# A wait in the middle of each burst of sixteen indirect transfers, and slot assignment behind the state-space operations

## The chip, the cores and the metric

The kernel runs on one core of a Trainium2 chip, in one launch. The metric is the device time in microseconds of that core: the median of three runs, beside one profiled execution with its trace. The engines are TensorE (PE; its weight loads have a row of their own, PEld), VectorE (DVE), ScalarE (ACT), GpSimd (POOL) and SyncE (SP), which issues DMAs.

## The reference

Four sequences of 1024 tokens with 64 channels go through one layer of three parts.

```python
h = tok(x)                            # retention, no softmax
h = h + ssm(layernorm(h))             # state-space scan over the 1024 tokens
h = h + moe(layernorm(h))             # the two best of 16 experts

# tok: q, k, v = x @ Wq + bq, x @ Wk + bk, x @ Wv + bv
#      y = ((d_gamma * (q @ k.T)) @ v) @ Wo + bo ; PReLU(y)
# ssm: A = exp(-softplus(delta)) ; u = (1 - A) * B * x_proj
#      s[t] = A[t] * s[t-1] + u[t] ; y = (C * s) @ Wy + by
# moe: top 2 of softmax(x @ gate_w + gate_b), renormalised
#      sum of weight * ((silu(x @ w1[e]) * (x @ w2[e])) @ w3[e])
```

## The kernel before, in words

The 4096 tokens are cut into four units of 1024 (two sequences, half of their length each). Each unit is eight tiles of 128 tokens (UT = 8). A written-out order of beats drives all engines: one loop over beats `m` stands in each engine's program, and a table `BEAT` says how many beats after its unit's attention (`unit_end(u)` = 16u + 17) each step of a unit is due. Two columns give the beat for units 0 to 2 and for unit 3. Within one beat the order is that of the loops in the engine's program. So attention of one unit, the state-space part of the unit before and the routing of the one before that are interleaved on in-order engines.

Units 0, 1 and 2 (parts r = 0, 1, 2) are routed: a token's row goes only through its two experts. Unit 3 is dense: its tokens go through all 16 experts, weighted. The steps of a routed unit that the change and the prediction touch are these:

- `count` (PE) counts the tokens per expert; `place` (VectorE, 5 instructions, L1265 to L1270) turns the counts into first slots; `give_slots` (`slots`, 3 instructions, L1276 to L1279) writes each token's two slot numbers; `spread` (2 instructions, L1285 and L1288) finds who owns each of 16 shared blocks.
- `owner_rows` (PE, L926) turns the owners into a row; `owners` (VectorE, L1294, L1295) makes integers of it. SP reads these and loads the owners' weights into `w12_shared` (`load_weights`, L483); in SP's queue `load_slots` (L468) of other groups stands before and behind them.
- `scatter(u)` (GpSimd, L565) writes the unit's rows into `slots_dram[r]`, 16 indirect DMAs of 128 rows of 256 bytes (32 KB), one per tile and choice, in a burst. SP's `load_slots` waits for all 16 before it reads them back in slot order.
- Groups of four slot blocks then go through hidden layer, silu and result (`hidden` L981, `silus` L688, `gated` L1306, `result` L998); ScalarE issues the stores of the results (L697).
- `gather(u)` (GpSimd, L575) fetches the results back with 16 indirect DMAs; eight count on one semaphore, eight on the next, and `combine` (L1353 to L1355) adds four tiles for each.

GpSimd's order is fixed: scatters of units 0, 1, 2, then gathers 0, 1, 2 (`POOL_ORDER`). The other work of the stretch is the state-space chain of the next unit on VectorE and PE: `product_x` (PE L852), `ssm_xs` (L1195), `product_b`, `ssm_bx` (L1201), `product_c`, two `ssm_scan` (L1210, they wait for ScalarE's `keep`), `ssm_read` (L1216), `ssm_out` (PE L881) and `residual` (L1221); and attention: `scores` (PE L811), `mix` (VectorE L1161), `pv` (PE L825). Unit 3's dense experts (L1031, L1043) come last.

Of the kernel before, what the change touches and what calls it, by code (L numbers as in the profile page):

```python
# [19 lines left out]
LAST = UNITS - 1  # L20
# [3 lines left out]
UT = BH * CW // P  # L24
# [7 lines left out]
ROUTED_UNITS = (0, 1, 2)  # L32
# [14 lines left out]
def part_and_group(n):  # L47
# [13 lines left out]
COMBINES = UT // LAST_TILES  # L61
# [13 lines left out]
    "relu": (1, 1), "sq1": (2, 2), "std1": (2, 4), "tanh_table": (6, 4), "turned": (4, 4), "tanh": (14, 6),  # L75
    "keep": (15, 11), "half": (21, 21), "sqrt_table": (14, 15), "sq2": (18, 18), "std2": (18, 18), "h": (20, 21),
    "center1": (2, 2), "turn": (5, 6), "d": (7, 7), "x": (8, 8), "b": (10, 12), "c": (12, 14), "out": (15, 16),
    "center2": (16, 17), "turn_h": (21, 19), "count": (24, 21), "owner_row": (28, 14), "prelu": (0, 0),
# [3 lines left out]
    "slots": (26, 24), "spread": (26, 27), "owners": (31, 35), "weights": (24, 22), "dispatch": (4, 22),  # L82
}

ROUTING = ("count", "owner_row", "place", "slots", "spread", "owners")
# [53 lines left out]
def unit_end(u):  # L139
    return UB * (u + 1) - 2 + PV_LAG  # L140


def due(name, m):

    units = ROUTED_UNITS if name in ROUTING else (DENSE_UNIT,) if name in DENSE_WORK else range(UNITS)
    return [u for u in units if m - unit_end(u) == BEAT[name][u == LAST]]

# [54 lines left out]
def build_layer(nc, xT, dgT, wqk, vecs, wssm, wgate, rows, wvo, wy, w12, w3, out):  # L202
    with ExitStack() as ctx:
# [60 lines left out]
        logits = sb("logits", [P, UT, NE])  # L264
# [250 lines left out]
        def _(pool):  # L515
# [42 lines left out]
            def scatter(u):  # L558
                r = part_of(u)
                pool.wait_ge(zeroed, 16 * PARTS)  # L560
                pool.wait_ge(norm_done[1], u + 1)
                pool.wait_ge(slot_done, r + 1)
                for i in range(UT):
                    for k in range(2):
                        pool.indirect_dma_start(  # L565
                            out=slots_dram[r], out_offset=bass.IndirectOffsetOnAxis(ap=slot_i[:, r, k, i:i + 1], axis=0),
                            in_=n2[:, u % 2, i, :], in_offset=None).then_inc(scattered[r], 16)

            def gather(u):
                r = part_of(u)  # L570
                for i in range(RES_BUFS):
                    pool.wait_ge(stored[i], 16 * ((r + 1) * GROUPS // 2 // RES_BUFS))
                for i in range(UT):
                    for k in range(2):
                        pool.indirect_dma_start(  # L575
                            out=back_v[:, r, i, k, :], out_offset=None, in_=results_dram[r],
                            in_offset=bass.IndirectOffsetOnAxis(ap=slot_i[:, r, k, i:i + 1], axis=0)
                        ).then_inc(gathered[r * COMBINES + i // LAST_TILES], 16)
# [558 lines left out]
        def _(dve):  # L1137
# [120 lines left out]
            def place(u):  # L1258

                n = UT * NE
                dve.wait_ge(count_done, part_of(u) + 1)
                ranks = count_bank(u)[:, 0:n].rearrange("p (i e) -> p i e", e=NE)
                link(dve.tensor_scalar(n_int[:, :], count_bank(u)[:, n:n + NE], 1.0, float(P - 1), ALU.max, ALU.add))  # L1265
                link(dve.tensor_scalar(n_int[:, :], n_int[:, :], -P, None, ALU.bitwise_and))
                link(dve.tensor_tensor_scan(first_slot[:, 1:NE], ones16[:, 1:NE], n_int[:, 0:NE - 1], 0.0, ALU.mult, ALU.add))
                link(dve.scalar_tensor_tensor(out=slot[:, :, :], in0=ranks, scalar=float(P),
                                              in1=first_slot[:, :].unsqueeze(1).broadcast_to(full), op0=ALU.is_ge, op1=ALU.mult))
                dve.scalar_tensor_tensor(out=slot[:, :, :], in0=ranks, scalar=-float(P), in1=slot[:, :, :],  # L1270
                                         op0=ALU.add, op1=ALU.add).then_inc(count_read, 1)
# [10 lines left out]
            def spread(u):  # L1282

                r = part_of(u)
                link(dve.tensor_tensor(is_past[:, :], first_slot[0:SHARED, :], block_at[:, :], ALU.is_le))  # L1285
                if r >= 1:
                    dve.wait_ge(owner_row, r)
                dve.tensor_reduce(owner_col[:, :], is_past[:, :], AX_X, ALU.add).then_inc(spread_done, 1)  # L1288
# [81 lines left out]
            for m in range(BEATS):  # L1370
# [7 lines left out]
                if m == GATE_W_BEAT:  # L1378
                    dve.wait_ge(cg_done, 1)
                    dve.tensor_copy(gate_w[:, :], side[:, 0, 0:2 * NE]).then_inc(gate_w_done, 1)  # L1380
                for u in due("place", m):
                    place(u)
                for u in due("slots", m):
                    give_slots(u)
                for u in due("spread", m):
                    spread(u)
                for u in due("owners", m):
                    owners(u)
                for u in due("weights", m):
# [28 lines left out]
                    ssm_read(u)  # L1418
                for u in due("residual", m):
                    residual(u)  # L1420
                for n, piece in expert_pieces_at(m):
                    expert_piece(n, piece)

# [44 lines left out]
```

## Time and profile before

| | |
|---|---|
| runs (us) | 354.47, 355.6, 357.7; median 355.6 |
| profiled execution | 352.18 us, span 350.4 us |
| busy: PE, VectorE, ScalarE, GpSimd | 265.0, 162.2, 123.9, 104.3 us |
| idle before GpSimd's scatters, waiting for slot numbers | 91.2 us in 3 waits |
| idle before GpSimd's gathers, waiting for stored results | 56.4 us in 3 waits |

All rows of the trace are from the one profiled execution, in us from its span's start. A row of the timeline has start, length, engine, line, operation, what is written from what, shapes and count; in square brackets stands the engine's idle time just before and what ended it ("remote" and "another core or an unknown queue": the profile can't say; "issue": it waited for nothing that the profile shows). A row of a stretch has its bounds and length, then for PE, PEld, VectorE, ScalarE and GpSimd the busy us and, in brackets, the number of instructions, then granted PE clock, DMA share and GB/s. A row of waits has who waited, for whom, then us in total, times, longest.

### The profile page before, as it was taken

What the parts mean: (1) busy time and instruction counts of PE and PEld (TensorE: products, weight loads), DVE (VectorE), ACT (ScalarE), POOL (GpSimd) and SP (SyncE); (2) the same over time, 40 slices, a digit from 0 to 9 for tenths busy, and PEclk for the clock granted to TensorE, in tenths of its full rate; (3) what the DMA queues carried; (4) which work ended last, traced back from release to release, by engine and by line L of the source; (5) the groups of instructions that cost most, each with busy time, mean ns of one, the idle gap of its engine ahead of it and who ended that gap; (6) DMA issues with size and microseconds to landing.
All of it is one profiled execution on the core that took longest, in us unless ns stands there. A gap on an engine that the chain in (4) does not pass through costs nothing.

```text
span 350.4 us, 4584 instructions
## 1 busy us (share of the span) xinstructions
PE 265.0 (76%) x1585; PEld 158.2 (45%) x1585; DVE 162.2 (46%) x291; ACT 123.9 (35%) x286; POOL 104.3 (30%) x126
## 2 busy tenths in 40 slices
PE   8999999989469665169794796389646974089995
PEld 6533333324223234047563685278535732066663
DVE  1535768889168660344720661015123461254663
ACT  3121753851347220957413551033201220024442
POOL 4008000007720575000773027700771057400000
PEclk9999999998969968565867698559955699569999
DMA  7999400000114014202040462133211221000100
GB/s 232 376 386 227 99 2 2 0 2 22 59 51 109 18 33 125 68 0 61 20 110 22 120 143 69 26 78 80 57 28 39 45 60 26 19 22 11 25 22 15
DMA packets 45286, 25.48 MB, mean 73 GB/s; under 512 B 32528, under 2 KB 40912, under 8 KB 45264
## 3 DMA queue, kind: packets, MB, share of 16 engines
q1 hardware_dynamic: 29488, 18.81, 19.5%
q10 hardware_dynamic: 12704, 3.23, 4.2%
q0 software_dynamic: 3072, 3.15, 3.5%
q8 instruction: 13, 0.21, 0.3%
q14 instruction: 9, 0.07, 0.1%
HBM read 16.27 MB, written 8.91 MB: 72 GB/s over the span
## 4 chain that ended last, share of the span: by engine, by line
PE 48%; issue 18%; another core or an unknown queue 13%; DVE 11%; ACT 9%; ACTq 0%; DVEq 0%; POOL 0%; POOLq 0%
PE ring L1031 9%; PE ring L981 8%; PE turn L998 7%; PE side L1043 4%; PE acc L825 4%; PE ring L811 4%; ACT squares L617 3%; PE side L852 3%; PE side L784 2%; DVE act L1306 1%; PE side L1018 1%; DVE mixed L1161 1%; DVE state L1210 1%; PE acc L942 1%
## 5 line engine op out<-in xcount | busy, mean ns | idle before, releaser
L565 POOL DMA_INDIRECT slots<-n,slot_i x48 | 47.9, 999 | 104.9 <-DVE slot_i L1279 91.2
L575 POOL DMA_INDIRECT back_v<-results,slot_i x48 | 45.4, 946 | 70.1 <-DMA results<-res 56.4
L688 ACT ACTIVATE silu<-ring 128x512 f32<-128x512 f32 x56 | 33.1, 597 | 88.7 <-remote 44.4
L1306 DVE TENSOR_TENSOR act<-ring,silu 128x512 f32<-128x512 f32 x56 | 37.6, 687 | 46.6 <-ACT silu L688 39.2
L1161 DVE TENSOR_TENSOR mixed<-ring,dg 128x1024 f32<-128x1024 f32 x32 | 38.7, 1219 | 18.0 <-remote 9.6
L981 PE MATMUL ring<-slots_t,w_shared 64*128 64x128 f32 x192 | 23.9, 339 | 22.7 <-issue 22.0
L825 PE MATMUL acc<-mixed,v 128*64 128x512 f32 x128 | 34.7, 640 | 6.5 <-DVE mixed L1161 6.5
L1031 PE MATMUL ring<-nT,w_sb 64*128 64x256 f32 x128 | 23.3, 442 | 16.6 <-DVE act L1306 16.1
L998 PE MATMUL turn<-w_sb,act 128*128 128x64 f32 (+1 forms) x192 | 31.6, 330 | 5.1 <-issue 5.1
L811 PE MATMUL ring<-kq 64*128 64x512 f32 x128 | 34.7, 650 | 0.0
L998 PEld LDWEIGHTS turn<-w_sb,act 128*128 128x128 f32 x192 | 30.6, 244 | 8.7 <-issue 8.0
L981 PEld LDWEIGHTS ring<-slots_t,w_shared 64*128 64x128 f32 x192 | 19.3, 231 | 28.2 <-issue 28.2
L1327 DVE TENSOR_TENSOR dg<-side,nT 128x512 f32<-128x512 f32 x12 | 8.3, 692 | 40.0 <-remote 24.4
L852 PE MATMUL side<-nT,wssm_sb 64*128 64x512 f32 x64 | 20.0, 705 | 4.8 <-DVE drive L1201 3.4
L1031 PEld LDWEIGHTS ring<-nT,w_sb 64*128 64x128 f32 x128 | 11.7, 202 | 23.8 <-issue 20.3
L981 PE MATMUL ring<-slots_t,w_sb 64*128 64x128 f32 x192 | 16.2, 321 | 7.7 <-DVE act L1306 7.7
L694 ACT ACTIVATE res<-turn 128x512 f32<-128x512 f32 x12 | 7.2, 596 | 40.1 <-remote 22.1
L1031 PE MATMUL ring<-dg,w_sb 64*128 64x256 f32 x128 | 21.1, 408 | 0.0
L811 PEld LDWEIGHTS ring<-kq 64*128 64x128 f32 x128 | 11.9, 199 | 17.1 <-issue 15.2
L825 PEld LDWEIGHTS acc<-mixed,v 128*64 128x64 f32 x128 | 7.4, 139 | 27.1 <-DVE mixed L1161 15.3
L981 PEld LDWEIGHTS ring<-slots_t,w_sb 64*128 64x128 f32 x192 | 14.2, 224 | 10.4 <-issue 10.1
L1043 PE MATMUL side<-act,w_sb 128*64 128x256 f32 x128 | 17.6, 397 | 0.0
(165 smaller groups left out, 320.5 us busy)
## 6 DMA issues: line engine op xcount, KB each, us to landing
dg<-dgT SPq DMA_DIRECT2D x8, 512.0 KB, 8.1
slots<-zeros SPq DMA_DIRECT2D x3, 1024.0 KB, 11.9
w_shared<-w SPq DMA_DIRECT2D x48, 64.0 KB, 2.1
slots<-slots SPq DMA_DIRECT2D x12, 256.0 KB
results<-res ACTq DMA_DIRECT2D x12, 256.0 KB
w_sb<-w SPq DMA_DIRECT2D x2, 1024.0 KB, 14.6
xs<-xT SPq DMA_DIRECT2D x4, 256.0 KB, 7.2
out<-h SPq DMA_DIRECT2D x16, 64.0 KB
```

What stands on the lines that cost most here:

```text
L565: pool.indirect_dma_start(out=slots_dram[r], out_offset=bass.IndirectOffsetOnAxis(ap=slot_i[:, r, k, i:i + 1], axis=0), in_=n2[:, u % 2, i ...
L575: pool.indirect_dma_start(out=back_v[:, r, i, k, :], out_offset=None, in_=results_dram[r], in_offset=bass.IndirectOffsetOnAxis(ap=slot_i[: ...
L688: s.activation(silu[:, n % 2], hidden_banks(n)[:, :, 0:PAIRS * P], ACT.Silu).then_inc(silu_done, 1)
L811: mm = pe.matmul(ring[:, 2 * (step % 2) + b, :], kq[rows_b(b), hh, 0, j * P:(j + 1) * P], kq[rows_b(b), hh, 1, th * CW:(th + 1) * CW], sta ...
L825: mm = pe.matmul(acc[rows_b(b), :], v[:, u // 2, j, b, :], mixed[:, step % MIX_BUFS, b, :], start=j == 0, stop=j == JT - 1)
L852: mm = pe.matmul(side[:, b, :], wssm_sb[rows_b(b), col:col + CH], nT[rows_b(b), :], start=True, stop=True)
L981: mm = pe.matmul(hidden_banks(p)[:, b, c:c + P], w[:, part * HID:(part + 1) * HID], slots_t[rows_b(b), n // 2 % 2, n % 2 * PAIRS + q, :], ...
L998: mm = pe.matmul(result_bank[:, (n % 2 * GB + k) * D:(n % 2 * GB + k + 1) * D], act[:, p % ACT_BUFS, k % 2, k // 2 * P:(k // 2 + 1) * P], ...
L1031: mm = pe.matmul(hidden_banks(p)[:, b, part * PAIRS * P:(part + 1) * PAIRS * P], w12_sb[rows_b(b), e, part * HID:(part + 1) * HID], x, sta ...
L1043: mm = pe.matmul(sum_bank[rows_b(b), :], w3_sb[:, e * D:(e + 1) * D], act[:, p % ACT_BUFS, b, :], start=e == 0, stop=e == NE - 1)
L1161: dve.tensor_tensor(mixed[:, step % MIX_BUFS], ring[:, r:r + 2, :], dg[:, u % 2, j, :].unsqueeze(1).broadcast_to([P, BH, CW]), ALU.mult).t ...
L1306: dve.tensor_tensor(act[:, n % ACT_BUFS], hidden_banks(n)[:, :, PAIRS * P:2 * PAIRS * P], silu[:, n % 2], ALU.mult).then_inc(act_done, 1)
```

## The change

In each of the six bursts GpSimd waits after the first eight transfers until all eight have landed, then issues the other eight. On VectorE `place`, `slots` and `spread` move from the head of a beat to behind the state-space operations of that beat. Routing steps take the second column of `BEAT` for unit 2, the last routed one: it keeps its beats, while units 0 and 1 have `place` one beat later, `slots`, `spread`, `owner_row` and `owners` two beats later. `count` stays.

```diff
-    "center2": (16, 17), "turn_h": (21, 19), "count": (24, 21), "owner_row": (28, 14), "prelu": (0, 0),
+    "center2": (16, 17), "turn_h": (21, 19), "count": (24, 24), "owner_row": (30, 28), "prelu": (0, 0),
...
-    "logits": (19, 18), "mark0": (19, 19), "one0": (22, 19), "mark1": (22, 20), "one1": (22, 21), "place": (26, 24),
-    "slots": (26, 24), "spread": (26, 27), "owners": (31, 35), "weights": (24, 22), "dispatch": (4, 22),
+    "logits": (19, 18), "mark0": (19, 19), "one0": (22, 19), "mark1": (22, 20), "one1": (22, 21), "place": (27, 26),
+    "slots": (28, 26), "spread": (28, 26), "owners": (33, 31), "weights": (24, 22), "dispatch": (4, 22),
...
-    return [u for u in units if m - unit_end(u) == BEAT[name][u == LAST]]
+    last = ROUTED_UNITS[-1] if name in ROUTING else LAST
+    return [u for u in units if m - unit_end(u) == BEAT[name][u == last]]
...
                 for i in range(UT):
+                    if i == UT // 2:
+                        pool.wait_ge(scattered[r], 16 * UT)
                     for k in range(2):
                         pool.indirect_dma_start(
...
                 for i in range(UT):
+                    if i == UT // 2:
+                        pool.wait_ge(gathered[r * COMBINES], 16 * UT)
                     for k in range(2):
                         pool.indirect_dma_start(
...
-                for u in due("place", m):
-                    place(u)
-                for u in due("slots", m):
-                    give_slots(u)
-                for u in due("spread", m):
-                    spread(u)
                 for u in due("owners", m):
                     owners(u)
...
                 for u in due("residual", m):
                     residual(u)
+                for u in due("place", m):
+                    place(u)
+                for u in due("slots", m):
+                    give_slots(u)
+                for u in due("spread", m):
+                    spread(u)
```

## Rows read from the trace of the kernel before

**Rows 1.** The page: busy totals, and the last chain's shares by engine.
```profile
PE 265.0 (76%) x1585; PEld 158.2 (45%) x1585; DVE 162.2 (46%) x291; ACT 123.9 (35%) x286; POOL 104.3 (30%) x126
...
PE 48%; issue 18%; another core or an unknown queue 13%; DVE 11%; ACT 9%; ACTq 0%; DVEq 0%; POOL 0%; POOLq 0%
```

**Rows 2.** The list of waits: us in total, times, longest.
```profile
ACT silu L688 <- remote: 44.4, 6, 9.8
```

**Rows 3.** The chain that ended last, in order of time: start, us, what.
```profile
250.54 7.49 issue
...
295.51 9.02 another core or an unknown queue
```

**Rows 4.** Timeline of GpSimd: first, eighth, sixteenth scatter; last of the fourth burst.
```profile
78.64 1.17 POOL L565 DMA_INDIRECT slots<-n,slot_i  x1 [44.01 <-DVE slot_i L1279]
...
87.71 0.95 POOL L565 DMA_INDIRECT slots<-n,slot_i  x1 [0.30 <-issue]
...
97.80 0.96 POOL L565 DMA_INDIRECT slots<-n,slot_i  x1 [0.30 <-issue]
...
226.10 0.94 POOL L575 DMA_INDIRECT back_v<-results,slot_i  x1 [0.30 <-issue]
```

**Rows 5.** Timeline of PE, VectorE and ScalarE inside the first burst.
```profile
87.83 1.99 PE L811 MATMUL ring<-kq 64*128 64x512 f32 x8
...
97.10 1.23 DVE L1161 TENSOR_TENSOR mixed<-ring,dg 128x1024 f32<-128x1024 f32 x1 [8.45 <-remote]
...
101.50 0.22 ACT L617 ACTIVATE squares<-turn 128x64 f32<-128x64 f32 x1 [6.22 <-remote]
```

**Rows 6.** Busy times by stretch, from each burst's first issue to PE's standstill.
```profile
78.64:91.91 13.27, 12.63 (x52) 5.42 (x52) 9.37 (x11) 2.41 (x8) 10.22 (x11) 0.87 0.12 39
116.64:134.20 17.56, 12.70 (x73) 7.16 (x74) 8.50 (x10) 4.58 (x6) 13.59 (x14) 0.81 0.16 47
166.83:184.50 17.67, 15.06 (x87) 10.42 (x83) 7.95 (x10) 4.66 (x7) 13.70 (x14) 0.71 0.27 70
207.28:212.76 5.48, 4.63 (x55) 4.01 (x51) 2.05 (x5) 1.79 (x3) 4.26 (x5) 1.00 0.74 171
244.50:250.54 6.04, 6.04 (x64) 5.24 (x63) 1.93 (x4) 1.79 (x3) 4.72 (x5) 1.00 0.30 67
283.36:293.35 9.99, 7.71 (x52) 4.26 (x52) 4.77 (x9) 1.19 (x2) 7.56 (x8) 1.00 0.16 36
```

**Rows 7.** Busy times by stretch, PE's standstills in the three gather bursts.
```profile
212.76:230.00 17.24, 7.18 (x31) 5.10 (x30) 0.69 (x1) 1.20 (x3) 10.93 (x12) 0.60 0.12 25
250.54:258.03 7.49, 0.00 (x1) 0.03 (x1) 1.44 (x3) 0.60 (x1) 5.66 (x6) 0.72 0.12 27
...
293.35:307.50 14.15, 0.00 (x0) 0.03 (x1) 3.57 (x7) 1.19 (x2) 7.55 (x8) 0.67 0.10 21
```

**Rows 8.** Timeline of PE behind the fourth burst.
```profile
229.96 0.81 PE L981 MATMUL ring<-slots_t,w_shared 64*128 64x128 f32 x4 [0.35 <-issue]
```

**Rows 9.** The page's DMA issues: tiles, queue, count, KB each, us to landing.
```profile
w_shared<-w SPq DMA_DIRECT2D x48, 64.0 KB, 2.1
```

**Rows 10.** Timeline of VectorE and PE around place, slots and spread.
```profile
75.37 0.17 DVE L1265 TENSOR_SCALAR n_int<-turn 128x16 int32<-128x16 f32 x1
...
77.85 0.16 DVE L1288 TENSOR_REDUCE owner_col<-is_past 16x1 f32<-16x16 f32 x1
77.94 1.28 DVE L1201 SCALAR_TENSOR_TENSOR drive<-side,vec,drive 128x1024 f32<-128x1024 f32 x1
...
121.64 2.34 DVE L1210 TENSOR_TENSOR_SCAN state<-keep,drive 128x512 f32<-128x512 f32 x2 [3.17 <-issue]
...
163.49 1.91 PE L852 MATMUL side<-nT,wssm_sb 64*128 64x512 f32 x4
...
166.25 1.28 DVE L1195 SCALAR_TENSOR_TENSOR drive<-side,vec,drive 128x1024 f32<-128x1024 f32 x1
...
167.59 1.13 PE L852 MATMUL side<-nT,wssm_sb 64*128 64x512 f32 x4 [0.28 <-DVE drive L1195]
```

## The prediction

> **What bounds the kernel now.** I read the totals first. TensorE (PE) is busy 76% of the span, but the shares of the chain that ended last give PE only 48%; 13% of the chain, some 45 us, is waiting for a releaser the profile can't name, and 18% more is "issue" [rows 1]. The list of waits puts the largest unnamed one on ScalarE's silu: 44.4 us in 6 waits, though all it needs is a finished PE matmul [rows 2]. In the chain in order of time such pieces lie inside GpSimd's bursts of indirect transfers; two stand here [rows 3]. A burst is 16 transfers, one each 1.26 us (0.96 us of work, 0.30 us idle), some 20 us long, and its cadence hardly moves whatever the others do [rows 4].
>
> So I looked at what the other engines do in the first burst, which starts at 78.64 us. PE's score matmuls end at 89.8 us; VectorE's mix needs nothing but these, yet starts at 97.10 us, after 8.45 us of idle time. ScalarE's squares wait in the same way until 101.50 us, while the burst's last issue ended at 98.76 us [rows 4, 5]. PE had done the work; the others heard of it late. The busy times by stretch then show when this begins. From the start of a burst to the point where PE stands still or creeps, PE gets through 52, 73, 87, 55, 64 and 52 matmuls, in 13.3, 17.6, 17.7, 5.5, 6.0 and 10.0 us [rows 6]. The count varies far less than the time does: PE seems to have a **reserve of about 55 matmuls per burst**, after which it creeps (31 matmuls in 17.24 us in the fourth burst) or waits for engines that have not heard of its work (14.15 us in the sixth) [rows 7]. Normal speed returns at 229.96 us, 2.9 us after the fourth burst's last issue ended at 227.04 us [rows 4, 8]. The reserve is my reading of the counts; no row names the cause. By it the bound of the second half of the kernel is the bursts, not PE.
>
> **The wait in the middle of a burst.** What is queued behind it on GpSimd is the second eight transfers, then the next burst. For the scatters nobody is near: each next burst waits for VectorE or for stored results anyway. The gathers' second eight are what a combine and the end of the stage wait for. The trace gives no landing for an indirect transfer, so its price needs bounds. Below: if the eighth has landed when the ninth would start, the wait costs nothing and does nothing. Nearest row: the weight loads, 64 KB each, land 2.1 us after their issue starts [rows 9]; an indirect transfer is half that size. Counted from the start of the eighth issue, the ninth is issued 0.85 us later than now (2.1 less 1.26). Counted from that issue's end, 1.8 us later (0.96 + 2.1 less 1.26). I take 0.85 us per burst, the row as it stands, and keep 0 and 1.8 for the range.
>
> What it buys is quiet time. Full recovery took 2.9 us after an issue's end, against the 0.30 us of a normal gap. An added 0.85 to 1.8 us gives back, if the reserve refills in proportion, 0.29 to 0.62 of it. I take 0.4, in the lower half as I took the lower pause: 22 matmuls per burst. At the rate at which PE worked before it stood still [rows 6], these are worth 2.2, 2.1 and 4.2 us in the gathers (22/55 of 5.48, 22/64 of 6.04, 22/52 of 9.99), 8.5 us together, and 5.6, 5.3 and 4.5 us in the scatters (22/52 of 13.27, 22/73 of 17.56, 22/87 of 17.67), 15.4 together. The gathers' I count whole, since the chain runs through their waits [rows 3]. Of the scatters' I count half, 7.7 us, as PE also waits there for VectorE and ScalarE. **Gain: 16.2 us.** Cost: the blocked state ends 0.85 us later, 2.6 us for three gathers and, by half, 1.3 us for three scatters.
>
> The Trainium skill has a price for the same thing: "DMA: Bandwidth & Descriptors", section "Anatomy of one DMA", puts a fixed cost of about 2.0 us on a transfer issued by GpSimd, which no row here shows. Counted from the issue's end that would be an estimate of 1.7 us more pause, 0.59 of the reserve and a sum near -14 us instead of mine.
>
> **Place, slots, spread behind the state-space operations.** For units 0 and 1 the ten VectorE instructions of these three take 2.6 us (75.37 to 78.01) and stand ahead of the second state-space product [rows 10]. They move behind that product (1.28 us), a mix (1.23 us [rows 5]) and two scans (2.34 us): slot numbers come some 5 us later, and in unit 1 up to 3.2 us more, as its scans sit behind an idle wait of 3.17 us [rows 10]. VectorE's work is the same; what stood ahead of the chain's product now stands ahead of its read, so I cost the chain at nothing; the cover is that PE has attention work either way, and without it the change of order is worth up to the 2.6 us, as a gain. GpSimd absorbs the later start: it idles far longer before each scatter (44.01 us before the first [rows 4]). The rows of the first two scatters are loaded only when the loads ahead of them and PE's turns allow; a scatter that moves by 5 to 8 us keeps its reserve and its length, but falls on other PE work: nothing, give or take 5 us.
>
> PE's owner row for these units moves by two beats past one product of the next unit; SP's weight loads wait for owners and move by two beats, and the loads of slots queued behind them in SP move too. The cover is PE's attention work, which goes ahead of the first use; without it the price is one mix and one product, some 2.5 us.
>
> For unit 2 the beats stay but the order in beat 75 turns: unit 3's first product (1.28 us) now goes first. It needs PE's product, which ends at 165.4 us (163.49 + 1.91), so it starts 0.8 us earlier than the 166.25 of now, and the routing runs from about 166.7 to 169.4 us. PE's owner row waits for its end, and in PE's queue unit 3's next product (at 167.59 now) stands behind that row [rows 10]. It starts near 169.7, so unit 3's chain is **2.1 us later**; I charge it in full.
>
> **Sum.** -16.2 + 2.6 + 1.3 + 2.1 = -10.2 us. The profiled execution took 352.18 us (span 350.4), the median of the runs is 355.6 us, 1% above it; I apply the difference to the median: **345.4 us**.
>
> **Rivals.** (1) *The reserve doesn't refill in so short a pause.* Slower: the bursts pause 0.85 to 1.8 us six times, 5 to 11 us, and unit 3's 2.1 us comes on top; a part of the scatters' pauses is hidden, and the later scatters may add a part of their 5 us: about +8 us, 363.6 us. It decides if the state needs its whole 2.9 us of quiet to end. For it: in the 0.30 us gaps of the fourth burst PE never gets free [rows 7]. Against: in the fifth burst PE came back at 258.03 us, the end of a wait of 7.49 us in which GpSimd issued six transfers and issued on [rows 3, 7], so the state can end inside a burst.
> The Trainium skill has a rule on this side: "DMA: Bandwidth & Descriptors", section "Rules for kernel authors", says to issue a DMA early and to wait on its semaphore late, so that its fixed cost is overlapped. By that rule this case holds; the waits that others have beside a burst are what it leaves aside.
> (2) *The pause refills everything.* Each half burst then has 55 matmuls, enough for the first and the last burst to run freely (52 in 13.3 and in 10.0 us). Gathers up to 5.5, 6.0 and 10.0 us, 21.5 together; scatters no more than some 25 us of stall, by half 12.5; less 6.0 of costs: -28 us, 327.6 us. Against it: the pause is a third to two thirds of the recovery.
> (3) *It does not do what it says:* the eighth has landed when the ninth is due, or the stall is only moved into the second half. Then unit 3's delay is left, and give or take the shifted scatters the time is 353 to 359 us, no change.
>
> **How the numbers follow.** A measurement of this kernel can tell about 1% from no change (its runs lie between 354.47 and 357.7 us). Forecast 0.44, its own range 340 to 352; rival 1 0.24; rival 2 0.13; rival 3 0.19. Faster by over 1% (below 352.0): the forecast less a little at its edge, and rival 2: 0.55. Within 1%: rival 3 and that edge, 0.21. Slower (above 359.2): 0.24. The range runs from 333, which leaves out the far half of rival 2, to 363, which leaves out the upper half of rival 1.
>
> **What would show it.** In the profile after: between the eighth and the ninth issue of every burst a gap of 1.1 to 2.1 us instead of 0.30; soon after it PE, SP and ScalarE back at full speed, and 70 to 80 matmuls per gather burst before PE's last standstill; fewer than 45 us of unnamed waits in the chain; in the last burst less than 14.15 us without matmuls. The first slot numbers come near 83 us, and unit 3's second product about 2 us later. I am wrong if the gap is there and PE creeps on through it (rival 1), if the gap stays at 0.30 us (rival 3), or if the later scatters fall on PE's busiest stretches and cost more than 5 us.

## The result and the profile after

The changed kernel takes 342.9 us by the median of ten runs (334.1 to 346.3), the kernel before 354.8 us beside it (353.0 to 357.7). The **ratio is 0.947, 95% interval 0.942 to 0.952**: faster by 5.3%, where the forecast was 2.9%. The changed kernel's runs spread much wider than those of before, and as a ratio with an interval takes only the runs near the fastest, here two, I give the medians beside it: 0.967, and 0.975 in a second measurement below. So the direction and the range (333 to 363 us) held; by the ratio the size was too small, by the medians (3.3% and 2.5%) it was near. The experiments show two terms of the sum that were too small, with opposite signs.

The profiled execution took 329.8 us, at the lower end of the spread. Page: busy totals and the last chain's shares, against [rows 1].

```profile
span 328.0 us, 4583 instructions
...
PE 265.3 (81%) x1585; PEld 155.4 (47%) x1585; DVE 162.1 (49%) x291; ACT 124.3 (38%) x286; POOL 104.2 (32%) x126
...
PE 56%; DVE 12%; issue 11%; ACT 9%; another core or an unknown queue 9%; DMA 1%; SPq 0%; DVEq 0%; ACTq 0%
```

PE's work is the same (265 us); the span around it is 22.4 us shorter. Of the chain, the unnamed releasers are 9% of 328 us, some 30 us instead of 45, and "issue" fell from 18% to 11%. The list of waits (us in total, times, longest), against [rows 2]:

```profile
ACT silu L693 <- remote: 25.4, 7, 6.6
...
PEld turn L931 <- DVE owner_col L1293: 11.3, 3, 5.5
...
PE turn L931 <- DVE owner_col L1293: 10.0, 3, 5.3
```

The unnamed wait of silu fell from 44.4 to 25.4 us. The last row is new in size: PE stands 10.0 us at the owner row. In the kernel before that row was this:

```profile
PE turn L926 <- DVE owner_col L1288: 1.4, 2, 0.7
```

GpSimd's timeline after, the eighth and ninth transfer of the first burst and of the sixth, against [rows 4]:

```profile
93.23 0.96 POOL L568 DMA_INDIRECT slots<-n,slot_i  x1 [0.30 <-issue]
95.62 0.96 POOL L568 DMA_INDIRECT slots<-n,slot_i  x1 [1.44 <-issue]
...
277.40 0.95 POOL L580 DMA_INDIRECT back_v<-results,slot_i  x1 [0.30 <-issue]
280.11 0.95 POOL L580 DMA_INDIRECT back_v<-results,slot_i  x1 [1.76 <-DMA back_v<-results,slot_i]
```

The wait works: GpSimd idles 1.44 to 2.00 us before the ninth transfer of the six bursts instead of 0.30, so 1.14 to 1.70 us more. What happens behind it is read from the stretches of the three gather bursts, cut at the ninth issue: bounds and length, then busy us and (in brackets) instructions of PE, PEld, VectorE, ScalarE, GpSimd, granted clock, DMA share, GB/s. The second halves of the kernel before:

```profile
217.37:227.04 9.67, 4.18 (x12) 2.98 (x12) 0.00 (x0) 0.00 (x0) 7.54 (x8) 0.50 0.13 27
...
254.50:264.17 9.67, 4.08 (x21) 2.99 (x21) 1.89 (x3) 0.60 (x1) 7.54 (x8) 0.50 0.13 28
...
293.36:303.04 9.68, 0.00 (x0) 0.00 (x0) 0.69 (x1) 0.60 (x1) 7.55 (x8) 0.75 0.13 27
```

And after:

```profile
215.61:225.31 9.70, 8.23 (x42) 6.88 (x42) 0.69 (x1) 1.69 (x3) 7.57 (x8) 0.50 0.36 79
...
248.50:258.21 9.71, 5.89 (x50) 4.94 (x48) 3.38 (x7) 1.62 (x3) 7.56 (x8) 0.84 0.24 52
...
280.11:289.85 9.74, 5.41 (x26) 3.70 (x28) 5.12 (x9) 1.79 (x3) 7.61 (x8) 0.65 0.18 39
```

GpSimd's eight transfers take the same 9.7 us. In that time PE now gets through 42, 50 and 26 matmuls instead of 12, 21 and none: 30, 29 and 26 more, where I had forecast 22. The standstill of 14.15 us in the sixth burst [rows 7] is now the last of these rows. The first two are the fifth burst's, where there was one standstill of 7.49 us:

```profile
248.19 2.08 PE L986 MATMUL ring<-slots_t,w_shared 64*128 64x128 f32 x16 [5.34 <-issue]
...
258.55 1.23 PE L1036 MATMUL ring<-nT,w_sb 64*128 64x256 f32 x4 [4.16 <-DVE act L1311]
...
284.44 1.23 PE L1036 MATMUL ring<-nT,w_sb 64*128 64x256 f32 x4 [4.78 <-issue]
```

The sixth burst's shrank by 9.4 us; my term gave that burst 4.2 us. In the fifth PE comes back inside the pause, at 248.19 us, and stands again from 254.39 us: one standstill became two, which together last no shorter.

### The profile page after: what moved, and what is told of

It is laid out like the page before. It is cut to its first block, busy times and chain, and to the rows that moved or that the text cites. A ratio compares the mean times of both kernels' runs of the same rounds, so it can differ in the third digit from the quotient of the medians.

```text
span 328.0 us, 4583 instructions
## 1 busy us (share of the span) xinstructions
PE 265.3 (81%) x1585; PEld 155.4 (47%) x1585; DVE 162.1 (49%) x291; ACT 124.3 (38%) x286; POOL 104.2 (32%) x126
## 4 chain that ended last, share of the span: by engine, by line
PE 56%; DVE 12%; issue 11%; ACT 9%; another core or an unknown queue 9%; DMA 1%; SPq 0%; DVEq 0%; ACTq 0%
PE ring L1036 11%; PE ring L986 7%; PE turn L1003 6%; PE acc L830 6%; PE side L857 5%; PE ring L816 5%; PE side L1048 4%; ACT squares L622 3%; PE side L789 2%; DVE state L1215 2%; DVE act L1311 2%; PE side L1023 2%; PE side L886 2%; ACT n L641 1%
## 5 line engine op out<-in xcount | busy, mean ns | idle before, releaser
L830 PE MATMUL acc<-mixed,v 128*64 128x512 f32 x128 | 36.6, 674 | 0.1
L816 PE MATMUL ring<-kq 64*128 64x512 f32 x128 | 33.6, 631 | 0.0
L1003 PEld LDWEIGHTS turn<-w_sb,act 128*128 128x128 f32 x192 | 28.3, 231 | 4.0 <-issue 2.0
L1003 PE MATMUL turn<-w_sb,act 128*128 128x64 f32 (+1 forms) x192 | 29.0, 315 | 0.0
L857 PE MATMUL side<-nT,wssm_sb 64*128 64x512 f32 x64 | 21.0, 737 | 7.4 <-ACT nT L649 5.7
L986 PE MATMUL ring<-slots_t,w_shared 64*128 64x128 f32 x192 | 18.2, 328 | 9.5 <-issue 9.0
L986 PE MATMUL ring<-slots_t,w_sb 64*128 64x128 f32 x192 | 21.9, 361 | 4.4 <-issue 4.1
L986 PEld LDWEIGHTS ring<-slots_t,w_sb 64*128 64x128 f32 x192 | 17.6, 251 | 8.9 <-issue 8.7
L986 PEld LDWEIGHTS ring<-slots_t,w_shared 64*128 64x128 f32 x192 | 15.4, 226 | 13.0 <-issue 13.0
L1048 PE MATMUL side<-act,w_sb 128*64 128x256 f32 x128 | 18.6, 414 | 0.0
```

The costliest lines, as they stand in the source:

```text
L816: mm = pe.matmul(ring[:, 2 * (step % 2) + b, :], kq[rows_b(b), hh, 0, j * P:(j + 1) * P], kq[rows_b(b), hh, 1, th * CW:(th + 1) * CW], sta ...
L830: mm = pe.matmul(acc[rows_b(b), :], v[:, u // 2, j, b, :], mixed[:, step % MIX_BUFS, b, :], start=j == 0, stop=j == JT - 1)
L857: mm = pe.matmul(side[:, b, :], wssm_sb[rows_b(b), col:col + CH], nT[rows_b(b), :], start=True, stop=True)
L986: mm = pe.matmul(hidden_banks(p)[:, b, c:c + P], w[:, part * HID:(part + 1) * HID], slots_t[rows_b(b), n // 2 % 2, n % 2 * PAIRS + q, :], ...
L1003: mm = pe.matmul(result_bank[:, (n % 2 * GB + k) * D:(n % 2 * GB + k + 1) * D], act[:, p % ACT_BUFS, k % 2, k // 2 * P:(k // 2 + 1) * P], ...
L1048: mm = pe.matmul(sum_bank[rows_b(b), :], w3_sb[:, e * D:(e + 1) * D], act[:, p % ACT_BUFS, b, :], start=e == 0, stop=e == NE - 1)
```

## The experiments

The theory: a burst's transfers use up a reserve of the other engines' progress, GpSimd's quiet time refills it, and that alone is the gain. Rivals: the gain comes from bursts and routing steps that moved onto other work; or it needs the landing, not the quiet time. Kernels that were measured together ran on the same chip, beside the kernel before. For each I give the ratio to the kernel before with its 95% interval, then the two medians.

### Which part carries the gain

**The waits alone** (`waits_only`), and each half of them:

```diff
                 for i in range(UT):
+                    if i == UT // 2:
+                        pool.wait_ge(scattered[r], 16 * UT)
...
                 for i in range(UT):
+                    if i == UT // 2:
+                        pool.wait_ge(gathered[r * COMBINES], 16 * UT)
```

> The kernel before with the six mid-burst waits alone; place, slots, spread and all beats stay. Quiet theory (the pause lets PE's reserve refill, and that is the whole gain): 326 to 342 us, at least as fast as the whole change (342.9 us median), because the 10.0 us that PE's owner row now waits for owners are not paid; a gap of 1.4 to 2 us between eighth and ninth issue, and 45 or more matmuls in the second half of the gather bursts. Moved-work theory (the gain comes from bursts and routing steps that fall on other work): 352 to 359 us. Rival 1 of the prediction (pauses only cost): 359 to 365 us.

Measured: **0.939 (0.932 to 0.947)**, 342.1 against 358.4 us. The waits alone are at least as good as the whole change (by the medians 0.955 against 0.967).

**The moves alone** (`move_only`: the changed kernel without those four lines).

```diff
-                    if i == UT // 2:
-                        pool.wait_ge(scattered[r], 16 * UT)
...
-                    if i == UT // 2:
-                        pool.wait_ge(gathered[r * COMBINES], 16 * UT)
```

> The changed kernel without the six waits: only the order and the beats of the routing steps differ from the kernel before. Quiet theory: 353 to 364 us, no gain, and up to 10 us lost to the owner row that waits in PE's queue (10.0 us in three waits in the changed kernel against 1.4 in two before) and to the later unit 3. Moved-work theory: 338 to 348 us, most of the gain.

Measured: **1.022 (1.016 to 1.028)**, 367.2 against 358.4 us. The rival of the moved work falls: the moves cost.

**The gathers' wait alone** (`gather_wait_only`).

```diff
+                    if i == UT // 2:
+                        pool.wait_ge(gathered[r * COMBINES], 16 * UT)
```

> The kernel before with the wait in the three gathers alone. Quiet theory: the second halves of the gather bursts carry 45 to 60 matmuls instead of 17, 23 and 0; most of the gain comes here, since the chain runs through the gathers' waits: 335 to 345 us. The prediction's own terms: 8.5 us gained less 2.6, so some 349 us. If the gathers' refill is not what counts: 352 to 358 us.

Measured: **0.961 (0.955 to 0.968)**, 346.5 against 358.4 us. The second halves of the gather bursts hold 27, 42 and 24 matmuls here, against 12, 21 and none: 15, 21 and 24 more.

**The scatters' wait alone** (`scatter_wait_only`).

```diff
+                    if i == UT // 2:
+                        pool.wait_ge(scattered[r], 16 * UT)
```

> The kernel before with the wait in the three scatters alone. Quiet theory with the prediction's half weight: 7.7 us gained less 1.3, so some 348 us. If PE has other waits in the scatters anyway (the second halves of the first two scatters of the changed kernel carry 16 and 40 matmuls against 24 and 56 before): 353 to 358 us, no gain. If the pause in a scatter only costs: 357 to 361 us.

Measured: **0.983 (0.977 to 0.989)**, 351.8 against 358.4 us. The two halves about add up: 3.9 and 1.7 are 5.6%, against 6.1% together.

**The changed kernel again** (`after_again`, no edit).

> The changed kernel once more, beside the others: 336 to 346 us. With the waits alone at 0.94 of the kernel before and the moves alone at 1.02, the sum of the parts would be 0.96; its earlier ratio was 0.947, medians 0.967.

Measured: 344.6 against 353.5 us by the medians (0.975), runs from 334.5 to 352.4.

### Quiet time or landing

**Other work in the place of the wait** (`quiet_work`; the three lines stand in the scatter's loop and in the gather's).

```diff
+        quiet = sb("quiet", [P, 16])
...
+                    if i == UT // 2:
+                        for _ in range(9):
+                            link(pool.memset(quiet[:, 0:16], 0.0))
```

> The kernel before with nine tiny writes of a spare tile on GpSimd (0.16 us each, about 1.5 us together) in the place of each mid-burst wait: GpSimd issues nothing for as long as in the wait, but doesn't wait for a landing. Quiet theory (what counts is that no transfer is issued): 338 to 348 us, as with the waits. Landing theory (what counts is that the transfers in flight have landed before the next is issued, or that GpSimd itself stands idle): 355 to 362 us, no gain, or less than a third of it.

Measured: **0.932 (0.923 to 0.941)**, 330.7 against 353.5 us, somewhat faster than I had given. GpSimd's timeline of this kernel in the sixth burst:

```profile
276.52 0.94 POOL L582 DMA_INDIRECT back_v<-results,slot_i  x1 [0.30 <-issue]
277.46 1.47 POOL L580 MEMSET quiet<- 128x16 f32 x9
279.21 0.95 POOL L582 DMA_INDIRECT back_v<-results,slot_i  x1 [0.27 <-issue]
```

GpSimd is busy here and waits for no landing; all that is left of the wait is 2.69 us from issue to issue instead of 1.25. The gain is as large. So it is the time without an issue that counts, and the landing theory falls.

**A longer pause** (`long_pause`: wait and the nine writes behind it, in both loops alike).

```diff
+                    if i == UT // 2:
+                        pool.wait_ge(scattered[r], 16 * UT)
+                        for _ in range(9):
+                            link(pool.memset(quiet[:, 0:16], 0.0))
```

> The kernel before with the mid-burst waits and, behind each, the nine tiny writes: pauses of about 3 us, as long as the recovery after a burst (2.9 us). If the pause of 1.4 to 2 us has refilled the reserve whole, 1.5 us more per burst only costs: 343 to 350 us. If it refills in proportion (the prediction's 0.4, or somewhat more), the longer pause gives the rest: 330 to 340 us.

Measured: **0.911 (0.903 to 0.920)**, 325.6 against 353.5 us. The single pause of the change had not refilled all; some 3 us more per burst in place of 1.5 give 8.9%, against 6.8% for `quiet_work` beside it: about a third more, which is less than in proportion.

**The same pause early in the burst** (`early_pause`, in both loops).

```diff
+                    if i == 1:
+                        for _ in range(9):
+                            link(pool.memset(quiet[:, 0:16], 0.0))
```

> The kernel before with the nine tiny writes (a pause of about 2 us in place of 0.30) behind the second transfer of each burst, not behind the eighth. Reserve with a ceiling: two transfers have hardly drained it, so the pause has little to give back and the standstills come as before, about 2 us later: 348 to 358 us. No ceiling, or simply a pause anywhere: 328 to 340 us, like the pause in the middle.

Measured: **0.984 (0.978 to 0.991)**, 350.3 against 354.3 us: a quarter of what the same pause gives behind the eighth transfer. PE's timeline in the sixth burst of this kernel, which begins at 285.65 us:

```profile
301.07 1.23 PE L1038 MATMUL ring<-nT,w_sb 64*128 64x256 f32 x4 [3.94 <-DVE act L1313]
...
310.90 1.22 PE L1038 MATMUL ring<-nT,w_sb 64*128 64x256 f32 x4 [5.19 <-DVE act L1313]
```

PE stands from 297.13 us on, 11.5 us into the burst (10.0 before), so the standstill came 1.5 us later, as long as the pause. It is broken up, as it wasn't before, but not avoided. This burst alone would say that a pause gives little back when little was used, a ceiling of the reserve. The whole bursts, first to last issue, don't bear that out as a rule. The first and the fourth burst with the early pause:

```profile
78.69:100.70 22.01, 13.81 (x64) 5.65 (x64) 13.61 (x20) 4.18 (x20) 17.01 (x25) 0.90 0.15 46
...
214.41:235.56 21.15, 14.27 (x116) 11.40 (x117) 2.71 (x4) 4.09 (x7) 16.15 (x25) 0.77 0.34 79
```

And with the same pause behind the eighth transfer (`quiet_work`):

```profile
79.09:100.68 21.59, 15.18 (x64) 6.35 (x64) 14.39 (x22) 6.96 (x41) 16.58 (x25) 0.84 0.19 56
...
196.29:217.45 21.16, 14.11 (x93) 10.27 (x89) 2.87 (x6) 3.58 (x6) 16.16 (x25) 0.66 0.40 86
```

The gather bursts hold 116, 123 and 76 matmuls with the early pause, against 93, 109 and 78 with the late one (79, 85 and 52 in the kernel before): in sum more, not fewer. It is ScalarE in the scatters that gets next to nothing from the early pause: 20, 6 and 8 instructions, against 41, 24 and 13 with the late one and 20, 6 and 7 before. In the profiles the early pause saves 7.0 us from the fourth burst's start to the end (136.1 against 143.1) and loses 7.1 us between the first and the fourth (135.7 against 128.6). So where the pause lies matters, in the scatters above all; that the reserve has a ceiling is not shown.

### More pauses, and many small ones

**A wait after every four transfers** (`waits_every4`).

```diff
+                    if i in (2, 4, 6):
+                        pool.wait_ge(scattered[r], 32 * i)
...
+                    if i in (2, 4, 6):
+                        pool.wait_ge(gathered[r * COMBINES + (i - 1) // LAST_TILES], 128 if i == 4 else 64)
```

> The kernel before with a wait for the landing after every four transfers: three pauses per burst instead of one, routing steps as before. Quiet theory: PE needs some 50 matmuls in five us, which is less than its reserve, so it never runs out; the unnamed waits inside the bursts nearly vanish, each burst is 2 to 3 us longer; 325 to 340 us, at or below the 342 us of one pause. If one pause already gives all there is to have and further ones only cost: 346 to 352 us.

Measured: **0.839 (0.832 to 0.846)**, 297.8 against 353.5 us, better than either kernel of the case and far better than the 325 to 340 us that I had given. Three rows of its six bursts, first to last issue (the first, the fourth, the sum):

```profile
79.35:103.00 23.65, 20.39 (x93) 8.05 (x93) 19.61 (x36) 10.84 (x50) 15.54 (x16) 0.93 0.20 62
...
189.30:213.22 23.92, 22.90 (x249) 20.04 (x249) 8.38 (x13) 10.10 (x18) 15.13 (x16) 0.98 0.53 119
...
sum 146.76, PE 111.92 PEld 75.51 DVE 76.92 ACT 58.31 POOL 92.97; mean PE 18.65 PEld 12.59 DVE 12.82 ACT 9.72 POOL 15.49
```

The same row for the kernel before, whose stretches were cut in the same way:

```profile
sum 120.78, PE 70.19 PEld 45.06 DVE 39.39 ACT 19.99 POOL 93.31; mean PE 11.70 PEld 7.51 DVE 6.57 ACT 3.33 POOL 15.55
```

The bursts are 26 us longer together, and in them PE works 42 us more, VectorE 38 and ScalarE 38. The fourth burst, where PE got through 55 matmuls and then crept [rows 6, 7], now holds 249 in 23.92 us with PE busy for 22.90.

Two things come with it. The mean granted clock of the profiled execution is 0.912, against 0.828 in the kernel before, and PE's 1585 matmuls take 246.3 us instead of 265.0. So up to 19 of the 56 us can be PE working faster, not standing less; no run here parts the two. (In the changed kernel PE's work is 265.3 us at 0.842, so its gain has no such share.) And the fifth and sixth bursts start 0.30 and 0.41 us after the one before them: GpSimd hardly waits for results there, and the length of the bursts begins to count.

**Two tiny writes behind every transfer, no wait** (`spread_quiet`).

```diff
                     for k in range(2):
+                        if 2 * i + k:
+                            link(pool.memset(quiet[:, 0:16], 0.0))
+                            link(pool.memset(quiet[:, 0:16], 0.0))
```

> The kernel before with two tiny writes of a spare tile behind every transfer (0.16 us each) and no wait: the same sum of quiet time per burst as with three pauses or more, but in fifteen short gaps. If it is the mean rate of the transfers that counts (the reserve drains with each transfer and refills with any quiet time): 295 to 310 us, as with three pauses. If a gap has to be long to be worth anything (the 0.30 us between two transfers give nothing): 345 to 362 us.

Measured: **0.847 (0.842 to 0.852)**, 307.4 against 356.5 us. Its timeline in the last burst:

```profile
247.91 0.95 POOL L582 DMA_INDIRECT back_v<-results,slot_i  x1 [0.27 <-POOL quiet L581]
248.87 0.13 POOL L580 MEMSET quiet<- 128x16 f32 x1
249.05 0.11 POOL L581 MEMSET quiet<- 128x16 f32 x1
249.43 0.95 POOL L582 DMA_INDIRECT back_v<-results,slot_i  x1 [0.27 <-POOL quiet L581]
```

No gap is long here. A transfer every 1.52 us instead of every 1.25 does as much as three pauses of 1.4 us or more. A gap need not be long; what these have in common is the mean rate of the transfers.

**One tiny write** (`spread_quiet1`).

```diff
+                        if 2 * i + k:
+                            link(pool.memset(quiet[:, 0:16], 0.0))
```

> The kernel before with one tiny write of a spare tile behind every transfer instead of two. Two lengthened the period of the transfers from 1.26 to 1.54 us (4.2 us per burst) and gave 0.847; one should lengthen it by less, to some 1.35 us. Rate theory (what counts is the sum of quiet time): 1.3 to 2 us more per burst, as much as one mid-burst pause, 325 to 345 us. If a threshold of the rate or of the gap lies between: within 1.5% of before. If any gap beyond 0.30 us does it all: 300 to 312 us.

Measured: **0.939 (0.932 to 0.946)**, 335.6 against 354.3 us, at a transfer every 1.35 us.

```profile
278.62 0.95 POOL L580 DMA_INDIRECT back_v<-results,slot_i  x1 [0.27 <-issue]
279.57 0.13 POOL L579 MEMSET quiet<- 128x16 f32 x1
279.97 0.95 POOL L580 DMA_INDIRECT back_v<-results,slot_i  x1 [0.27 <-issue]
```

Fifteen times 0.10 us is 1.5 us of quiet per burst, as in one pause, and the gain is that of one pause too.

**After every two** (`waits_every2`).

```diff
+                    if i >= 1:
+                        pool.wait_ge(scattered[r], 32 * i)
...
+                    if i >= 1:
+                        pool.wait_ge(gathered[r * COMBINES + (i - 1) // LAST_TILES], 32 * (i - (i - 1) // LAST_TILES * LAST_TILES))
```

> The kernel before with a wait for the landing after every two transfers: seven pauses per burst, each burst some 8 us longer than before. Quiet theory: one pause per burst gave 0.939, three gave 0.839; the long standstills inside the bursts are nearly gone with three, so little is left to win, and the gathers' own length begins to count: 288 to 300 us. If the gain goes on in proportion to the pauses: below 285 us. If the longer bursts now set the end: 300 to 315 us.

Measured: **0.852 (0.848 to 0.856)**, 304.2 against 356.5 us: the third case, the longer bursts. The shares of the chain that ended last:

```profile
DMA 30%; PE 22%; issue 18%; POOL 15%; DVE 8%; ACT 5%; POOLq 0%; SPq 0%; DVEq 0%; ACTq 0%
```

The landings of transfers, none of the chain with three pauses, are 30% of it here.

**After every one** (`waits_each`).

```diff
+                        if 2 * i + k:
+                            pool.wait_ge(scattered[r], 16 * (2 * i + k))
...
+                        if 2 * i + k:
+                            n_before = (2 * i + k - 1) % UT + 1
+                            pool.wait_ge(gathered[r * COMBINES + (2 * i + k - 1) // UT], 16 * n_before)
```

> The kernel before with a wait for the landing after every transfer: fifteen pauses per burst, each burst some 18 us longer, 38 instead of 20. Quiet theory: no standstill of PE is left inside bursts, but slots and results come up to 18 us later at each of the six bursts and PE waits for slots instead, with a name: 300 to 325 us, slower than three pauses. If the standstills still cost most: below 290 us.

Measured: **1.007 (1.002 to 1.011)**, 359.2 against 356.5 us. Here the waits have names again:

```profile
ACT silu L693 <- PE ring L1036: 89.6, 32, 16.0
POOL back_v L580 <- DMA back_v<-results,slot_i: 84.2, 45, 2.9
POOL slots L567 <- DMA slots<-n,slot_i: 74.9, 45, 3.3
```

The shares of its last chain:

```profile
DMA 49%; PE 20%; issue 15%; DVE 7%; ACT 5%; POOL 2%; POOLq 0%; DVEq 0%; ACTq 0%
```

The bursts now last 39 to 46 us each and follow one another almost without a break (at most 3.31 us), and the landings are 49% of the last chain: the bursts' own length sets the end. I had given 300 to 325 us: too little for the longer bursts. Put together, by the quiet time added per burst (us, read from the gaps or from how much longer the bursts are): 1.5 early 0.984, 1.1 to 1.7 in mid-burst or spread over fifteen gaps 0.93 to 0.94, 2.7 to 3.4 in one pause 0.911, 3.4 to 5.4 in three pauses or fifteen gaps 0.84 to 0.85, 9 to 15 0.852, 19 to 26 1.007. They were measured on several chips, each against the kernel before on its own. The best tried has some 4 us more, a fifth of the burst; between 5 and 9 us nothing was tried.

### What the moves cost

**The order alone** (`order_only`: place, slots, spread behind `residual` on VectorE, the old beats).

```diff
-                for u in due("place", m):
-                    place(u)
...
                 for u in due("residual", m):
                     residual(u)
+                for u in due("place", m):
+                    place(u)
+                for u in due("slots", m):
+                    give_slots(u)
+                for u in due("spread", m):
+                    spread(u)
```

> The kernel before with place, slots and spread behind the state-space operations of their beat, in the old beats and without waits. The moves together cost 2.2%. If it is the order (scatters later, unit 3's chain later): 1.5 to 2.5% slower, 359 to 363 us against 354 of before. If it is the two beats later (PE's owner row with its 10.0 us of waits): within 1% of before.

Measured: **1.009 (1.004 to 1.014)**, 360.8 against 356.5 us. That is within the 1% of the second case: the order alone is the smaller part of the cost.

**The moves alone again, and with PE's owner row later** (`move_only_again`; `move_owner_later`):

```diff
-    "center2": (16, 17), "turn_h": (21, 19), "count": (24, 24), "owner_row": (30, 28), "prelu": (0, 0),
+    "center2": (16, 17), "turn_h": (21, 19), "count": (24, 24), "owner_row": (32, 28), "prelu": (0, 0),
```

> The moves alone once more, beside the other: 361 to 369 us, 1.02 of the kernel before.

Measured: **1.031 (1.026 to 1.036)**, 368.6 against 357.7 us.

> The moves without the six waits, with PE's owner row of units 0 and 1 two more beats later (32 instead of 30), so that PE gets to it when the owners are there. If PE's standing at the owner row (9.7 us in three waits, some 7.5 of it in units 0 and 1) carries the cost of the moves: 355 to 359 us, near the kernel before plus the 0.9% of the order. If the later scatters carry it: 362 to 368 us, as with the moves alone.

Measured: **1.014 (1.010 to 1.017)**, 362.5 against 357.7 us. The row of PE's wait, with the moves alone and then with the later owner row:

```profile
PE turn L927 <- DVE owner_col L1289: 9.8, 3, 5.3
```

```profile
PE turn L927 <- DVE owner_col L1289: 0.8, 1, 0.8
```

Of the 3.1% on that chip 1.7% went with the 9.0 us of waits at the owner row; the rest, 1.4%, is near the 0.9% of the order. So PE's standing there is the larger part of the moves' cost. The times that I had given were too low for this chip, where the kernel before takes 357.7 us: 362.5 us lies in the range of the other case, and only the ratios beside each other tell the two apart.

**The changed kernel with waits every four** (`after_every4`).

```diff
-                    if i == UT // 2:
-                        pool.wait_ge(scattered[r], 16 * UT)
+                    if i in (2, 4, 6):
+                        pool.wait_ge(scattered[r], 32 * i)
...
-                    if i == UT // 2:
-                        pool.wait_ge(gathered[r * COMBINES], 16 * UT)
+                    if i in (2, 4, 6):
+                        pool.wait_ge(gathered[r * COMBINES + (i - 1) // LAST_TILES], 128 if i == 4 else 64)
```

> The changed kernel with a wait after every four transfers instead of every eight. The moves alone cost 2.2%, the three waits alone gave 0.839. If the moves' cost is their own (PE's owner row waits up to 5 us in units 0 and 1): 302 to 312 us, 0.85 to 0.87. If it came only from scatters that fell on other PE work in the blocked state: 294 to 302 us, as without the moves.

Measured: **0.846 (0.841 to 0.852)**, 300.6 against 354.3 us. Beside 0.839 (0.832 to 0.846) without the moves, on another chip, the intervals meet: whether the moves still cost anything here isn't settled.

## Why the prediction missed the size

**The reserve.** What the experiments bear out is that transfers in close order use up the other engines' progress, and that time without an issue gives it back. That it is a number of matmuls with a ceiling is not borne out (`early_pause`). With three pauses the fourth burst has no standstill left; in the six bursts together PE is still without work for 35 of 147 us, against 51 of 121 before. The pause came where it was forecast, eighth to ninth, and in the range given (0 to 1.8 us more), but at 1.14 to 1.70 us instead of the 0.85 I took.

**The step that failed is the worth of the gathers' refill: 8.5 us, less 2.6 of cost.** Alone, the gathers' waits measure 3.9% (3.2 to 4.5), 13.7 us of 355, or 11.9 us by the medians, not 5.9. The count of matmuls was about right: 15, 21 and 24 more in `gather_wait_only`, where I had 22 in each. (My 0.4 of the reserve is at the lower end of what my own proportion makes of the changed kernel's pause, 0.39 to 0.59, 1.14 and 1.70 over 2.9.) What failed is the price of a matmul. I priced the 22 at the rate at which PE works while it is free, 5.48 us for 55 in the fourth burst, 0.10 us each, and 0.13 us in the mean of the three bursts. But what the pause saves is time in the blocked state, where PE took 17.24 us for 31 [rows 7], 0.56 us each, or did none at all in 14.15 us. By the runs the price lies between: 13.7 us and the 4.3 us by which the three gathers' pauses were longer there, over 60 matmuls, are 0.30 us each (0.27 by the medians). The blocked rate would be too high, since 15 to 30 matmuls at 0.56 us are 8 to 17 us in the fourth burst alone, and from its start to the fifth's the profiles show 3.3 us less with the gathers' waits alone and 4.4 us less with the whole change. In the sixth burst the standstill shrank by 9.4 us in the changed kernel, against 4.2 forecast; with the gathers' waits alone it is 5.95 us and a second of 1.89, so 6.3 us less. Why the price is what it is within these bounds stays open.

**The scatters**, counted by half, gave 7.7 less 1.3, 6.4 us; measured 1.7% (1.1 to 2.3), 6.0 us. The number held, but it has the same free price in it, and ScalarE's part in the scatters (`early_pause`) stood in no term. That it came out is luck as far as the runs show.

**The moves** were charged with 2.1 us, for unit 3 alone. Measured 2.2% (1.6 to 2.8) and 3.1% (2.6 to 3.6), 8 to 11 us of 355. Unit 3's part was near: its second product on PE starts 5.66 us after its first (162.08 and 167.74), 4.10 before [rows 10], 1.6 us later against 2.1. What failed here is "nothing" for the owner row in units 0 and 1. I named PE's attention work as the cover and 2.5 us as the price without it; but the owner row stands ahead of that work in PE's queue, and PE came to it 2.48 and 5.31 us before VectorE had the owners. Unit 1's is this row after:

```profile
126.02 0.21 PE L931 MATMUL turn<-ident,owner_col 16*1 16x16 f32 x2 [5.31 <-DVE owner_col L1293]
```

I had looked at what VectorE and GpSimd would find later and not at PE's queue in those units.

**So the two errors partly cancel:** 21.5 us from the waits (6.1% of 355) less 8 to 11 from the moves is 10 to 14 us, and I had 10.2. (The waits are 16 us by the medians.) The changed kernel itself saves 9 to 12 us by the medians of its two measurements, 19 by the ratio of 0.947. That my sum is near the medians is luck: it charged too little for the gathers' refill and too little for the moves. What the changed kernel's wide spread comes from wasn't tried.

**The rivals.** No refill (363.6 us) and no effect (353 to 359) are out by the rows of PE behind the pause. The full refill (327.6 us) is out for this change, since a longer pause gave more; with three pauses PE no longer runs out in the fourth burst, and the gain, 57 us (16.1% of 355), is twice that rival's 28, though that is more pauses than the rival spoke of and has a faster clock in it. The rule of "DMA: Bandwidth & Descriptors", "Rules for kernel authors" in the Trainium skill, to wait on a DMA late, spoke against the change; here one early wait per burst gave 6.1%. The rule's price shows with more of them: seven per burst (0.852) gave no more than three (0.839), and fifteen lost all of it (1.007). The section "Anatomy of one DMA" of that page of the Trainium skill gave an estimate of 1.7 us for the added pause; the gathers' ninth transfers show 1.46 to 1.70 us and the scatters' 1.14 to 1.32.

**The signs I had named:** the gap (1.1 to 2.1 us) came, at 1.44 to 2.00. PE was faster soon after it in the fourth and the fifth burst; in the sixth it came back only 4.3 us after the ninth issue. The gather bursts were to hold 70 to 80 matmuls before PE's last standstill. The fourth has no standstill of a microsecond in its 109, the fifth has 111 ahead of its last, but the sixth only 52, as before: there PE stops 0.4 us ahead of the ninth transfer, and the pause made the standstill shorter, not later. That sign failed in the sixth. The chain was to have under 45 us unnamed: 30. The first slot numbers were to come near 83 us: the last instruction that writes them ends at 83.25.

## What to carry to other kernels

When other engines stall during a burst of indirect transfers and the trace names no releaser, try first to slow the burst: a fifth more time in it, in three pauses or in fifteen small gaps, took 15 to 16% off this kernel, and twice the time took it all back. Bound what a stall's end gives back by two prices, the free rate and the rate inside the stall; here the truth lay between, and the free rate alone was less than half of it. Follow a delayed step into every in-order queue that takes its result: the engine that waits there stops for all that stands behind it.

## What was not expected of the hardware

A transfer every 1.52 to 1.54 us instead of every 1.25 to 1.26, by 0.28 us of other work on GpSimd, was worth 15% (0.847). Landing after an issue's end can be read from `waits_each`: 84.2 us in 45 waits, 1.87 us in the mean for a gather's transfer, 74.9 us in 45, 1.66 us for a scatter's; the shortest gap was 1.43. A gap is an upper bound of the landing: in `long_pause`, where a tiny write and not a transfer stands behind the wait, the shortest is 1.22 us.

What the reserve is, in the chip, no row names; that spacing the transfers brings the other engines' work back is shown, the cause behind it stays open. One candidate the trace of the kernel before can rule out for two bursts: a wait for instructions to be loaded. From 207.28 to 230 us and from 283.36 to 307.5 us its DMA records hold transfers of queues 0, 1 and 10 alone, and the loads of instructions are on queues 8 and 14.
